# Softmax maxima and sums turned on VectorE instead of TensorE, and one ones-product for the four-head groups

### What does this kernel compute?

```python
# layer 0: 16 heads of 32; layer 1: 8 heads of 64; B = 8, S = 512
x = x + tanh(g_xattn[0]) * xattn0(ctx, layernorm(x), b, seq_len)
x = x + tanh(g_ffn[0]) * tanh(layernorm(x) @ W @ A1 @ A2 + bias)
x = x + tanh(g_xattn[1]) * xattn1(ctx, layernorm(x), seq_mask, b)
x = x + tanh(g_ffn[1]) * quantised_gated_ffn(layernorm(x))

def xattn(memory, query, bias_and_mask):
    k_mem, v_mem = split(memory, 2, axis=2)
    logits = einsum('bhqd,bhkd->bhqk', Q * dh ** -0.5, K) + bias_and_mask
    weights = softmax(logits, axis=-1)
    return einsum('bhqk,bhkd->bhqd', weights, V)
```

### What does the change do?

Each query block now takes every fourth query (weights read as `j:S:T`), so that VectorE's transpose, which works on blocks of 32 x 32, gives rows that four DMAs put in place. `maxT`, `sumT` and their ScalarE evictions are gone. The product with ones goes to a bank of the scores' ring with its rows in four blocks of 32 partitions, and VectorE transposes it. In layer 0 GpSimd also adds the two halves of the keys (a third addition, `k == 2`), and the product with ones runs once over the result, two slots later than before; in layer 1 it runs over both halves, as before. The gate is multiplied in by the scaling of the output. Some steps of the schedule move: the query chain has three slots between blocks from the third batch on, and the end of a phase is one slot later in layer 0 and one earlier in layer 1.

```diff
-                self.x[s + 4 * g + 4, 0] = "maxT", ph, g
                 self.put(self.sp_end, s + 4 * g + 4, "max_rows", ph, g)
                 end = s + 4 * g + LAG_B + 5
-                self.x[end, 1] = "sums", ph, g
-                self.put(self.d, end + 1, "sumT", ph, g)
-                self.put(self.d, end + 1, "back", ph, g)
+                later = 0 if PHASES[ph][0] else 2
+                self.put(self.d, end + later, "sums", ph, g)
+                self.put(self.d, end + later, "back", ph, g)
                 for k in (0, 1):
                     at = s + 4 * g + LAG_B + 2 * k + 2
                     for half in range(heads_of(ph) // 2):
                         self.put(self.pool, at + half, "add", ph, g, k, half)
+                        if k and not PHASES[ph][0]:
+                            self.put(self.pool, end + half, "add", ph, g, 2, half)
...
-                self.put(self.sp, at + 2 * t - 3 if b else FIRST_SLOT, "x_load", "q0", b, t)
-                done = self.query(at + (2 if b else 1) * t, ph, t, "q0")
+                step = 3 if b > 1 else 2 if b else 1
+                self.put(self.sp, at + step * t - 3 if b else FIRST_SLOT, "x_load", "q0", b, t)
+                done = self.query(at + step * t, ph, t, "q0")
...
-        end = s + 4 * (G - 1) + LAG_B + 7 + 4 * (ph == 1)
+        end = s + 4 * (G - 1) + LAG_B + (6 if layer else 8) + 4 * (ph == 1)
...
-                done = nc.tensor.matmul(d_bank(n), qs[0:K, g, k, P * j:P * j + P], kT[0:K, b % 2, 4 * g + k, :],
+                done = nc.tensor.matmul(d_bank(n), qs[0:K, g, k, j:S:T], kT[0:K, b % 2, 4 * g + k, :],
                                         start=(i == 0), stop=last)
...
-        def sums_back(ph, g):
-            n = plan.D["sumT", ph, g]
-            taken(pe, ("sums", ph, g))
+        def sums(ph, g):
+            n, hs = plan.D["sums", ph, g], heads_of(ph)
+            pe.wait_ge(acc_step, plan.ADD["add", ph, g, 1 if hs == 2 else 2, hs // 2 - 1] + 1)
             pe.wait_ge(d_free, n - 2)
-            for j in range(T):
-                done = nc.tensor.transpose(d_bank(n)[:, P * j:P * j + P], sums[:, P * j:P * j + P], ident[:, :])
+            for k in (0, 1) if hs == 2 else (1,):
+                both = acc[:, k, 0:hs, :].rearrange("p h (j i a) -> p i h j a", j=T, i=4)
+                for i in range(4):
+                    done = nc.tensor.matmul(d_bank(n)[32 * i:32 * i + 32, 0:P * hs].rearrange("p (h j a) -> p h j a", h=hs, j=T),
+                                            ones[:, :], both[:, i], start=(k == 0 or hs == 4), stop=(k == 1))
             done.then_inc(d_full, 1)
...
+            nc.vector.tensor_copy(mx[:, :, 0:hs], values).then_inc(m_step, 1)
+            dve.wait_ge(m_step, 3 * k + 1)
+            nc.vector.tensor_tensor(mx[:, :, hs:2 * hs], values, mx[:, :, 0:hs].bitcast(F32), ALU.subtract).then_inc(m_step, 1)
+            dve.wait_ge(m_step, 3 * k + 2)
+            if k:
+                was = divmod(k - 1, G)
+                dve.wait_ge(m_in[was[1]], max_rows(was[0]))
+            nc.vector.transpose(mx_rows[:, :].rearrange("p (a j) -> p j a", j=T), mx[:, :, :].bitcast(F32)).then_inc(m_step, 1)
...
+            nc.vector.transpose(totals[:, 0:P * hs], d_bank(n)[:, 0:P * hs]).then_inc(d_free, 1)
+            dve.wait_ge(d_free, n + 1)
+            nc.vector.reciprocal(rinv[:, 0:T * hs].rearrange("p (t h) -> p h t", h=hs),
+                                 totals[:, 0:P * hs:32].rearrange("p (h t) -> p h t", h=hs)).then_inc(r_step, 1)
...
         def add(ph, g, k, pr):
+            hs = slice(2 * pr, 2 * pr + 2)
+            if k == 2:
+                pool.wait_ge(acc_step, plan.ADD["add", ph, g, 1, pr] + 1)
+                nc.gpsimd.tensor_tensor(acc[:, 1, hs, :], acc[:, 0, hs, :], acc[:, 1, hs, :], ALU.add).then_inc(acc_step, 1)
+                return
...
         def max_to_rows(ph, g):
-            taken(sp, ("maxT", ph, g))
-            for h in range(heads_of(ph)):
-                sp.dma_start(qs[ROWS_QK:ROWS_MAX, g, stacks(ph, g, h)[-1], :].bitcast(F32),
-                             rows[2 * h:2 * h + 2, :].bitcast(F32)).then_inc(m_in[g], 16)
+            hs, layer = heads_of(ph), PHASES[ph][0]
+            sp.wait_ge(m_step, 3 * group(ph, g) + 3)
+            for i in range(4):
+                sp.dma_start(qs[ROWS_QK:ROWS_MAX, g, layer::1 + layer, P * i:P * i + P].bitcast(F32),
+                             mx_rows[32 * i:32 * i + 2 * hs, :]).then_inc(m_in[g], 16)
```

More of the change, by code:

```diff
@@ L196, in number @@
             for what in self.pe_steps(s):
-                (d if what[0] in ("S", "sumT", "back") else v if what[0] == "PV" else a).append(what)
+                (d if what[0] in ("S", "sums", "back") else v if what[0] == "PV" else a).append(what)
         self.D, self.A, self.V = ({w: n for n, w in enumerate(k)} for k in (d, a, v))
@@ L245, in phase1 @@
     o_sb = sb("o_sb", [P, T, D], F32)
-    sums = sb("sums", [P, S], F32)
+    totals = sb("totals", [P, S], F32)
     nmax = sb("nmax", [P, 2, 16], F32)
-    mx = sb("mx", [P, 7 * T + P], F32R)
+    mx = sb("mx", [P, T, 32], F32R)
+    mx_rows = sb("mx_rows", [P, P], F32)
     rows = sb("rows", [P, S], F32R)
@@ L414, in x_job @@
                 pe.wait_ge(a_free, n - 1)
-            if kind == "maxT":
-                g = what[2]
-                pe.wait_ge(m_step, 2 * group(ph, g) + 2)
-                for j in range(T):
[L419 to L428, removed]
+            if kind == "qT":
                 t = what[2]
@@ L485, in pe_program @@
                     values(*what[1:])
-                elif what[0] == "sumT":
-                    sums_back(*what[1:])
+                elif what[0] == "sums":
+                    sums(*what[1:])
                 elif what[0] == "back":
@@ L493, in max_rows @@
     def max_rows(ph):
-        return 16 * sum(heads_of(i) for i in range(ph + 1))
+        return 64 * (ph + 1)
     def act_program(act):
@@ L608, in split_max @@
             if k:
-                was = divmod(k - 1, G)
[L610 to L615, removed]
+                dve.wait_ge(m_step, 3 * k)
+            nc.vector.tensor_copy(mx[:, :, 0:hs], values).then_inc(m_step, 1)
[3 more added lines that the diff above has]
+            if k:
+                was = divmod(k - 1, G)
+                dve.wait_ge(m_in[was[1]], max_rows(was[0]))
+            nc.vector.transpose(mx_rows[:, :].rearrange("p (a j) -> p j a", j=T), mx[:, :, :].bitcast(F32)).then_inc(m_step, 1)
         def inverse(ph, g):
-            n, k, hs = plan.D["sumT", ph, g], group(ph, g), heads_of(ph)
-            layer = PHASES[ph][0]
+            n, k, hs = plan.D["sums", ph, g], group(ph, g), heads_of(ph)
             dve.wait_ge(d_full, n + 1)
@@ L623, in inverse @@
                 dve.wait_ge(d_free, plan.D["back", was[0], was[1]] + 1)
[L624 to L633, removed]
@@ L634, in inverse @@
-            dve.wait_ge(r_step, 2 * k + 1)
-            nc.vector.tensor_scalar(rinv[:, 0:T * hs], rinv[:, 0:T * hs], gates[:, layer:layer + 1], None,
-                                    ALU.mult).then_inc(r_step, 1)
+            nc.vector.transpose(totals[:, 0:P * hs], d_bank(n)[:, 0:P * hs]).then_inc(d_free, 1)
+            dve.wait_ge(d_free, n + 1)
+            nc.vector.reciprocal(rinv[:, 0:T * hs].rearrange("p (t h) -> p h t", h=hs),
+                                 totals[:, 0:P * hs:32].rearrange("p (h t) -> p h t", h=hs)).then_inc(r_step, 1)
@@ L638, in scaled @@
         def scaled(ph, g):
             n, k, hs = plan.D["back", ph, g], group(ph, g), heads_of(ph)
+            layer = PHASES[ph][0]
             dve.wait_ge(d_full, n + 1)
-            dve.wait_ge(r_step, 2 * k + 2)
+            dve.wait_ge(r_step, k + 1)
             if ph and g == 0:
                 dve.wait_ge(x_added, T * ph)
[L644 to L647, removed]
+            nc.vector.scalar_tensor_tensor(o_sb[:, :, P * g:P * g + P].rearrange("p t (h d) -> p t h d", h=hs),
+                                           d_bank(n).rearrange("p (t h d) -> p t h d", t=T, h=hs), gates[:, layer:layer + 1],
+                                           rinv[:, 0:T * hs].rearrange("p (t h) -> p t h", h=hs).unsqueeze(3).broadcast_to(
+                                               [P, T, hs, P // hs]), ALU.mult, ALU.mult).then_inc(d_free, 1)
@@ L713, in dve_program @@
             for what in plan.d.get(s, []):
-                (inverse if what[0] == "sumT" else scaled)(*what[1:])
+                (inverse if what[0] == "sums" else scaled)(*what[1:])
             for what in plan.dve.get(s, []):
@@ L724, in add @@
         def add(ph, g, k, pr):
+            hs = slice(2 * pr, 2 * pr + 2)
[3 more added lines that the diff above has]
+                return
             m = plan.V["PV", ph, g, 2 * k]
-            if k == 0 and pr == 0 and group(ph, g):
+            if group(ph, g) and pr == 0:
                 was = divmod(group(ph, g) - 1, G)
-                filled(pool, ("sums", was[0], was[1]))
```

(7 more changed lines are left out.)

### What did one profiled run look like?

The page is one execution under the profiler, slowest core; times in us unless marked ns, Lnnn a source line. Parts: engine busy times, 40 slices in busy tenths (PEclk is TensorE's granted clock), DMA queues, the critical chain, the costliest instruction groups (busy, mean ns, idle before and its releaser), DMA issues. The chain is left out here.

```text
span 2407.7 us, 28397 instructions
## 1 busy us (share of the span) xinstructions
PE 2070.9 (86%) x9663; PEld 1342.0 (56%) x9663; DVE 1434.2 (60%) x2184; ACT 1241.8 (52%) x1435; POOL 980.1 (41%) x1002
## 2 busy tenths in 40 slices
PE   2799699998999999989999676999999999049999
PEld 1554354544544544445445335788888777038887
DVE  3456247647556566575564438677656689975554
ACT  2355445646546456456465232222257756975554
POOL 3256545746738557467375343111113357000000
PEclk9999899999999999999999887999999999569999
DMA  7763358656755765665541515557459846945442
GB/s 193 199 136 73 101 142 172 155 139 162 172 142 132 174 155 154 141 174 144 148 120 41 152 35 202 201 193 257 154 192 320 299 152 246 339 155 166 159 151 84
DMA packets 239028, 398.79 MB, mean 166 GB/s; under 512 B 20458, under 2 KB 108666, under 8 KB 238108
## 3 DMA queue, kind: packets, MB, share of 16 engines
q1 hardware_dynamic: 238308, 395.92, 57.1%
q10 hardware_dynamic: 576, 1.05, 0.1%
HBM read 242.92 MB, written 153.21 MB: 165 GB/s over the span
## 5 line engine op out<-in xcount | busy, mean ns | idle before, releaser
L602 DVE TENSOR_REDUCE nmax<-psum 128x1 f32<-128x512 f32 x768 | 500.8, 685 | 390.1 <-PE psum L373 388.3
L731 POOL TENSOR_TENSOR acc<-p 128x1024 f32<-128x1024 f32 x192 | 455.4, 2382 | 235.7 <-PE psum L426 130.0
L510 ACT ACTIVATE p<-psum,key_bias 128x1024 f32<-128x1024 f32 x384 | 414.5, 1112 | 176.1 <-PE psum L389 161.1
L373 PE MATMUL psum<-kT,qs 102*128 102x512 f32 (+1 forms) x1024 | 393.2, 448 | 76.7 <-DVE nmax L602 42.9
L389 PE MATMUL psum<-qs,kT 98*128 98x512 f32 (+1 forms) x1024 | 315.6, 410 | 43.2 <-ACT cq L540 25.5
L373 PEld LDWEIGHTS psum<-kT,qs 102*128 102x128 f32 (+1 forms) x1024 | 193.5, 199 | 235.3 <-DVE nmax L602 129.6
L405 PE MATMUL psum<-p,v 128*32 128x512 f32 (+1 forms) x1536 | 283.7, 626 | 0.4 <-ACT p L510 0.4
L1331 PE MATMUL psum<-x_hl,gate_hl 128*128 128x512 f32 x1152 | 273.6, 396 | 4.9 <-issue 4.9
L1378 PE MATMUL psum<-w_hl,o_hl 128*128 128x512 f32 x1152 | 263.6, 391 | 4.8 <-issue 4.8
L1331 PE MATMUL psum<-x_hl,w_hl 128*128 128x512 f32 x1152 | 265.1, 392 | 1.2 <-ACT ev L1403 1.2
L389 PEld LDWEIGHTS psum<-qs,kT 98*128 98x128 f32 (+1 forms) x1024 | 190.8, 194 | 109.8 <-ACT cq L540 32.9
(11 more groups left out here) (137 smaller groups left out, 2470.8 us busy)
## 6 DMA issues: line engine op xcount, KB each, us to landing
qs<-q_parts SPq DMA_DIRECT2D x192, 256.0 KB
raw_up<-up SPq DMA_DIRECT2D x90, 512.0 KB, 4.5
q_parts<-cq SPq DMA_DIRECT2D x122, 256.0 KB, 3.1
kT<-k_parts SPq DMA_DIRECT2D x96, 256.0 KB
gate<-ev SPq DMA_DIRECT2D x48, 512.0 KB, 3.3
work<-gate SPq DMA_DIRECT2D x48, 512.0 KB, 6.0
up<-ev SPq DMA_DIRECT2D x48, 512.0 KB, 3.2
x<-in_x SPq DMA_DIRECT2D x64, 256.0 KB, 5.3
```

Source lines behind the costliest of these rows:

```text
L373: done = nc.tensor.matmul(d_bank(n), qs[0:K, g, k, P * j:P * j + P], kT[0:K, b % 2, 4 * g + k, :], start=(i == 0), stop=last)
L510: nc.scalar.activation(p[:, m % P_RING, 2 * pr:2 * pr + 2, :], pair(n), ACT.Exp, bias=key_bias[:, layer, b, kc:kc + 1]).then_inc(a_free, 1)
L602: nc.vector.tensor_reduce(nmax[:, group(ph, g) % 2, col:col + 1], d_bank(n), AX.X, ALU.max).then_inc(d_free, 1)
L731: nc.gpsimd.tensor_tensor(acc[:, k, hs, :], p[:, m % P_RING, hs, :], p[:, (m + 1) % P_RING, hs, :], ALU.add).then_inc(acc_step, 1)
```

### How fast was the old version?

| | |
|---|---|
| time, median of 3 | 2413.77 us (2411.94 to 2414.85) |
| profiled execution | 2409.46 us, span 2407.7 us |
| mean granted TensorE clock | 0.945 |
| PE busy | 2070.9 us (86%) |
| PE weight load busy | 1342.0 us (56%) |
| VectorE busy | 1434.2 us (60%) |
| ScalarE busy | 1241.8 us (52%) |
| GpSimd busy | 980.1 us (41%) |

### What happened to the run time?

New time over old: 1.0178, so slower.

The changed kernel takes 2457.36 us (median of four, 2448.33 to 2465.12) beside 2414.31 us for the kernel before: a ratio of 1.0178, 95% interval 1.0134 to 1.0222. It is slower by 43 us, where 58 us of gain were forecast. The profiled execution has a span of 2446.5 us, 38.8 us more than before, and a mean granted clock of 0.923 instead of 0.945.

What follows compares the result with a forecast made beforehand. TensorE was taken to bound the attention stage: 118 us saved there (86 transposes, 32 ones-products), less 40 for GpSimd and 20 for VectorE, gives 2414 - 58 = 2356 us. Range: 2310 to 2430 us, 8 times in 10.

Steps and rivals of the forecast that it cites:

- TensorE sets the pace: Attention stage, first 1,440 us: TensorE bounds it, so all 118 us of work removed from it count as gain.
- The term for GpSimd: Attention stage, four-head phases: 64 more additions fill GpSimd, stalling ScalarE then TensorE through the exponentials' ring; 40 us taken back.
- The term for VectorE: Attention stage: added transposes of maxima and sums, less a scaling, hold TensorE up through score banks; 20 us taken back.
- The strongest way to the other side: Attention stage: stepped score-weight loads, 75% longer, stand out 115 us, to 2,471 us; chance of slower by over 0.2%: 0.23.
- The sum: Attention stage: 86 us of transposes and 32 of ones-products saved, less 40 for GpSimd and 20 for VectorE: 58 us gain.

### Why was the prediction wrong?

**The cause of the outcome.** GpSimd's third addition, 64 of 2.38 us, with the two slots of delay for the sums that come with it, made the kernel slower. Without both the changed kernel takes 0.9986 of the time before instead of 1.0178, 1.9% or 46 us apart; added alone to the kernel before, they cost 2.6%, 63 us, although they shorten TensorE's work. No run has the delay without the addition, but the way that the trace shows runs through the addition: GpSimd's queue is full where a four-head phase ends and the next phase begins (29.48 us busy in one stretch of 30), exponentials wait for a place in their ring (ScalarE's wait for the additions is 127.4 us, 23.9 without the third addition, 14.0 in the kernel before), and TensorE waits for ScalarE (39.6, 14.9 and 10.6 us). The addition makes TensorE idle 49.7 us longer in the changed kernel; 24.7 us of that are waits for exponentials, 11.0 for the rows of maxima, 7.4 for the sums and 5.7 for VectorE. TensorE's other long wait in the changed kernel, 73.9 us for VectorE's maxima instead of 42.9, is mostly there without the addition too (68.2 us for VectorE).

**"TensorE sets the pace".** This is the step that failed. It was read from two stretches of 30 us in which TensorE was busy 95 and 100% of the time, and all 118 us taken from it were counted as gain. The whole attention stage of the kernel before gives another share, 1214.49 us busy of 1365, or 89%, so TensorE was idle for 150 us (stretch, length, busy us of PE, PEld, DVE, ACT and POOL, granted clock, DMA share, GB/s):

```profile
55.00:1420.00 1365.00, 1214.49 (x5828) 642.24 (x5828) 749.52 (x1394) 718.16 (x914) 765.28 (x809) 0.96 0.57 140
```

With three of every four transposes of the maxima and sums taken out of the kernel before and nothing put in their place (63 us by their count, 45 us by the busy time of what is left), the time fell by 0.46%, 11 us. With GpSimd's additions halved as well, the same transposes were worth 31 us. So TensorE's work counted for a sixth to a quarter as it was, and for half to two thirds once GpSimd was relieved: GpSimd is part of what hid the gain. Through what is not settled. Waiting is the smaller part: TensorE's idle time rose by 11.3 us in the first case and by 7.6 in the second, while its busy time fell by 26.5 and 34.8 us. The other part goes with the clock, which was lower with less work on TensorE: from 0.944 to 0.937 on the mean of the runs in the first case, from 0.943 to 0.940 in the second. That is 33 and 10 us more at half clock, worth up to 16 and 5 us by an estimate that counts half of this time as lost. The Trainium skill says in "Trainium Kernel Development and Optimization", section Performance Expectations, that matmul busy time is a bad measure of how close a kernel is to its roofline, because matmuls are pipelined. The trace agrees with the warning: 512 matmuls fewer in the changed kernel left the busy time at 2065.1 us, 5.8 less, though the lower clock has a share in that.

**The term for GpSimd.** 40 us were taken back for it, 5 in each of 8 phases, with the right mechanism: the queue full in four-head phases, the ring of three, ScalarE and then TensorE. The size was short: forecast were 32 us saved on TensorE less 40, a loss of 8 us; measured were losses of 46 us inside the changed kernel and 63 us alone. GpSimd's queue stood near an edge: with its additions halved, 210 us less, the kernel before gained only 19 us, while 152 us more cost 63. Two things were left out. One is the place: the third addition of two heads stands before an addition that frees exponentials; with the two swapped, and no work less, ScalarE's wait for the additions fell from 127.4 to 78.0 us and the time from 1.0178 to 1.0142, the latter within the scatter. The other is the clock: TensorE ran 377 us at 1.2 GHz instead of 265. If half of the time at that level is lost, the 112 us more are worth 56 us, an estimate of the most. But with the score weights read side by side the changed kernel had a lower clock still (0.914 instead of 0.919 on the mean of four runs each) and took the same time. No run holds the clock fixed, so how much of the loss is the wait itself and how much the clock that followed is not settled.

**The term for VectorE.** 20 us were taken back. Doubling the new work, some 65 us more, raised the time by 0.4%, about 10 us. That is what more of it costs and not what the first of it cost: with the third addition out, TensorE still waits 68.2 us for VectorE instead of 42.9, 25 us more. The term was not what went wrong, at its size or near it. There was little gain to eat: VectorE's turning, with the addition out and the weights plain, brings 0.55%, 13 us (with it go the four DMAs and the moved steps of the schedule, which no run takes apart), close to the 11 us that taking most of the transposes from TensorE brings by itself.

**The strongest way to the other side.** It foresaw a slower kernel by way of the stepped weight load. Its premise came true: the load went from 196 to 314 ns, 60% longer. Its price did not: with plain weights the changed kernel takes 1.0182 of the time before, with stepped ones 1.0178. The longer load stays hidden there; with the third addition out, plain weights are 0.4% faster (0.9945 and 0.9986), with intervals that overlap. In the changed kernel's timeline one score matmul starts at 918.76 and the next but two at 919.47:

```profile
918.76 0.40 PE L376 MATMUL psum<-kT,qs 102*128 102x512 f32 x1
...
919.47 0.40 PE L376 MATMUL psum<-kT,qs 102*128 102x512 f32 x1
```

and in the kernel before at 907.66 and 908.36:

```profile
907.66 0.39 PE L373 MATMUL psum<-kT,qs 102*128 102x512 f32 x1
...
908.36 0.40 PE L373 MATMUL psum<-kT,qs 102*128 102x512 f32 x1
```

Three matmuls take 0.71 us against 0.70. The Trainium skill, "Advanced Engine Details and Errata", section Memory Cachelines, says that the SBUF has lines of 16 bytes and that accesses which each go to another line pay a penalty. The step of four words is 16 bytes, and the 118 ns more are in line with it.

**The sum.** Forecast: 118 - 40 - 20 = 58 us of gain. Measured: about 13 us from moving the turning to VectorE, some 46 us lost through the addition with the ones-product's 32 us already in it, and some 10 us, within the scatter, for the stepped load: 43 us slower. Of the 101 us between forecast and result, 53 lie in the turning (86 - 20 = 66 us forecast, 13 measured), 38 in the addition (a loss of 8 forecast, 46 measured) and 10 in the load.

### What carries over to other kernels?

A TensorE that is busy 95% of a stretch need not set the pace of its stage: before work taken from it is counted as gain, take some of it away in an experiment, and see whether the time moves. An engine whose in-order work frees a short ring may stand at an edge where less work brings little and more work costs much: here 210 us less brought 19 us and 152 us more cost 63, at a busy share of 41% over the program and 83% in the fullest stretch of 30 us. In such a queue it is worth a try to put what frees a buffer ahead of what frees nothing: here the wait for the buffers fell by 49 us, the time by no more than the scatter.

### What did the runs show of the hardware?

VectorE's small copies of the maxima got slower in the changed kernel. The changed kernel, one line (minimum, median, maximum in ns):

```profile
L591 DVE CAST mx<-nmax x64: 172/588/6899, 77.5 to 1452.5; 128x16 fp32r<-128x16 f32 x32, 128x8 fp32r<-128x8 f32 x32
```

and the kernel before:

```profile
L612 DVE CAST mx<-nmax x64: 172/176/1647, 79.1 to 1409.9; 128x16 fp32r<-128x16 f32 x32, 128x8 fp32r<-128x8 f32 x32
```

A copy of 8 or 16 elements, 172 ns at its shortest, has a median of 588 instead of 176 ns and once took 6.9 us. With the third addition out of the changed kernel, the median is 175 ns again, but the 64 copies still take 43.7 us in all, where they take 54.9 in the changed kernel and 17.7 in the kernel before. So only a part of the growth goes with the third addition. The Trainium skill, "SBUF — State Buffer", section Who interferes with whom, says that VectorE's copies and casts can contend with GpSimd for one pair of ports, which the one that issues first holds for its whole instruction. The trace agrees where a copy starts 0.02 us after an addition of GpSimd (622.49 after 622.47) and takes 2.41 us beside its 2.40. The longest copy, 6.9 us, is longer than two such additions, and no run shows what else held it. What share of the lost time this is was not isolated.

VectorE's transpose of blocks of 32 x 32 took 717 ns for 128 x 512 four-byte elements from PSUM and 416 ns for 128 x 128 in SBUF, where four TensorE transposes of 128 x 128 had kept TensorE busy 675 ns.
